# A prologue without a break in its transfers, and the softmax weighting of the row attention on GpSimd

**Profile.** The page is one execution under the profiler, slowest core; times in us unless marked ns, Lnnn a source line. Parts: engine busy times, 40 slices in busy tenths (PEclk is TensorE's granted clock), DMA queues, the critical chain, the costliest instruction groups (busy, mean ns, idle before and its releaser), DMA issues.

```text
span 748.8 us, 15845 instructions
## 1 busy us (share of the span) xinstructions
PE 672.0 (90%) x5229; PEld 622.0 (83%) x5229; DVE 499.8 (67%) x1611; ACT 379.5 (51%) x785; POOL 293.6 (39%) x204
## 2 busy tenths in 40 slices
PE   3578899999999999999999999999998677079998
PEld 2578799999999999999999999999987555068877
DVE  3585667768686776868677686867776478861156
ACT  1244455655556565555656555555442554573343
POOL 2232535645535564553556455355300501340000
PEclk9799999999999999999999999999999988689999
DMA  6964071624426163442716344260022007400012
GB/s 197 261 197 125 2 195 26 183 76 121 132 64 189 26 177 79 117 132 65 190 28 174 82 114 132 64 193 13 1 69 60 19 17 196 142 1 1 0 45 83
DMA packets 56649, 74.67 MB, mean 100 GB/s; under 512 B 5203, under 2 KB 54055, under 8 KB 56615
## 3 DMA queue, kind: packets, MB, share of 16 engines
q1 hardware_dynamic: 55239, 72.80, 35.1%
q10 hardware_dynamic: 1376, 1.42, 0.7%
HBM read 69.34 MB, written 4.85 MB: 99 GB/s over the span
## 4 chain that ended last, share of the span: by engine, by line
PE 80%; DVE 10%; DMA 3%; ACT 3%; issue 2%; SPq 1%; POOL 1%; DVEq 0%
PE ps L794 29%; PE ps L951 9%; PE ps L981 9%; PE ps L943 5%; PE ps L1229 4%; PE ps L833 3%; DMA x_raw<-in_x 2%; PE ps L857 2%; PE ps L1272 2%; PE ps L820 2%; PE ps L846 2%; PE ps L1241 2%; PE ps L868 2%; PE ps L1147 1%; PE ps L1253 1%
## 5 line engine op out<-in xcount | busy, mean ns | idle before, releaser
L469 POOL TENSOR_TENSOR x_lo<-x_raw,x_hi 128x1512 fp32r<-128x1512 f32 (+1 forms) x45 | 157.0, 3488 | 258.1 <-DVE patch L1491 107.3
L794 PE MATMUL ps<-x_hi,w_hi 128*128 128x378 f32 (+1 forms) x564 | 177.5, 359 | 10.8 <-ACT pe_t L552 10.2
L794 PE MATMUL ps<-x_lo,w_hi 128*128 128x378 f32 (+1 forms) x376 | 129.2, 344 | 0.0
L794 PE MATMUL ps<-x_hi,w_lo 128*128 128x378 f32 (+1 forms) x376 | 128.7, 342 | 0.0
L794 PEld LDWEIGHTS ps<-x_hi,w_hi 128*128 128x128 f32 x564 | 104.1, 192 | 12.9 <-issue 8.9
L1587 DVE BATCH_NORM_STATS2 stats<-tok 126x6 f32<-126x256 f32 x160 | 63.1, 420 | 52.8 <-ACT tok L608 52.8
L951 PE MATMUL ps<-qk,pe_t 128*126 128x112 f32 x640 | 83.3, 273 | 0.0
L981 PE MATMUL ps<-spread,tok 126*128 126x112 f32 (+1 forms) x640 | 79.4, 279 | 2.8 <-DVE spread L1645 2.8
L981 PEld LDWEIGHTS ps<-spread,tok 126*128 126x128 f32 x640 | 75.4, 195 | 5.7 <-DVE spread L1645 5.6
L951 PEld LDWEIGHTS ps<-qk,pe_t 128*126 128x126 f32 x640 | 77.5, 191 | 0.0
L552 ACT ACTIVATE pe_t<-ps 128x378 f32<-128x378 f32 (+1 forms) x96 | 46.2, 482 | 57.8 <-PE ps L794 57.8
(11 more groups left out here) (295 smaller groups left out, 1210.4 us busy)
## 6 DMA issues: line engine op xcount, KB each, us to landing
x_raw<-in_x SPq DMA_DIRECT2D x32, 756.0 KB
x_raw<-in_x SPq DMA_DIRECT2D x16, 792.0 KB
x_raw<-in_x SPq DMA_DIRECT2D x64, 94.5 KB
x_raw<-in_x SPq DMA_DIRECT2D x32, 112.2 KB
x_raw<-in_x SPq DMA_DIRECT2D x32, 99.0 KB
h_rows<-tower_rows SPq DMA_DIRECT2D x18, 127.0 KB
out_rows<-y_rows SPq DMA_DIRECT2D x18, 126.0 KB
tower_rows<-patch SPq DMA_DIRECT2D x16, 129.0 KB
```

The lines of the kernel that those rows point to most:

```text
L469: pool.tensor_tensor(x_lo[:, 0:KFULL, c:c + n], x_raw[:, 0:KFULL, c:c + n], x_hi[:, 0:KFULL, c:c + n].bitcast(F32), ALU.subtract).then_inc ...
L794: mm = pe.matmul(ps[:, m, 0:w], wt[:, k, P * m:P * m + P], xt[:, k, c:c + w], start=(i == 0), stop=(i == NPR - 1))
```

**Starting point.**

- median of 3 runs: 753.12 us (749.68 to 753.13)
- profiled execution: 750.3 us, its span 748.8 us
- PE busy: 672.0 us (90%)
- DVE busy: 499.8 us (67%)
- ACT busy: 379.5 us (51%)
- POOL busy: 293.6 us (39%)
- PE busy in 20 to 30 us, in 40 to 50 us: 1.97 us, 5.12 us
- DVE busy in 30 to 40, in 40 to 50, in 600 to 620 us: 9.62 us, 9.52 us, 15.26 us

**Reference program.**

```python
def _forward(pixel_values, conv_w, ...):
    pe = jax.lax.conv_general_dilated(pixel_values, conv_w, (14, 14), 'VALID', ...)
    grid = pe.reshape(b, C, h, 3, h, 3)
    red = grid.mean(axis=(3, 5)).reshape(b, C, hw).transpose(0, 2, 1)
    win = grid.transpose(0, 2, 4, 3, 5, 1).reshape(b, hw, 9, C)
    q = _ln(red, la_ln_q_g, la_ln_q_b) @ la_wq
    kv = _ln(win, la_ln_kv_g, la_ln_kv_b) @ la_wkv
    ...
    attn = softmax(einsum('bhnd,bhnkd->bhnk', q * scale, k_))
    local_out = red + einsum('bhnk,bhnkd->bhnd', attn, v_)... @ la_proj_w + la_proj_b
    gq = _ln(cls, ga_ln_q_g, ga_ln_q_b) @ ga_wq
    gkv = _ln(local_out, ga_ln_kv_g, ga_ln_kv_b) @ ga_wkv
    ...
    return concatenate([local_out @ mod_w + mod_b, cls_out], axis=1)

h = _forward(x, ...)
h = concatenate([cls_tok, h], axis=1)
n = _layernorm(h)
scores = einsum('bid,bjd->bij', n, n)
h = h + einsum('bij,bjd->bid', softmax(scores, axis=1), n)
h = h + _L0_ffn_ref(_layernorm(h), w_router, w_fc, w_gate, w_proj)
```

**Modification.** The three blocks of group 0 are issued one after the other. The scaling of the value weights and the last step of the folded keys go from VectorE to ScalarE, whose order in the prologue is new: the results of the convolution's first block are moved ahead of the rounding of block 2. The remainders of block 2 of group 0 and of block 0 of group 1 go from GpSimd to VectorE. In the row attention the multiplication of a tile by its inverted sums goes from VectorE to GpSimd, between GpSimd's normalisations.

```diff
-            load(0, 0)
-
-            sp.wait_ge(raw_in[0], RAW)
-            load(0, 1)
-            load(0, 2)
+            for j in range(NB):
+                load(0, j)
...
-            split_lo(0, 2, begun=0)
-            split_lo(1, 0, begun=2)
+            pool.wait_ge(lo_made, NB + 2)
             split_lo(1, 2)
...
+            def weight_rows(t):
+                pool.wait_ge(inverted, t + 1)
+                pool.tensor_scalar(s_slots[0:R, t % 4, :], s_slots[0:R, t % 4, :], soft2[0:R, t % 4, 2:3], None, ALU.mult)\
+                    .then_inc(weighted, 1)
+
-            for t in range(0, NT, 2):
+            for t in (0, 2, 4):
                 normal(t)
+            for t in range(LATE):
+                if t % 2 == 0 and t + 6 < LATE:
+                    normal(t + 6)
+                if t == LATE - 1:
+                    for late in (LATE, LATE + 2):
+                        normal(late)
+                weight_rows(t)
+            for t in LOTS[1]:
+                weight_rows(t)
...
-            split_hi(0, 0)
             act.dma_start(col_vectors[:, :, :], a["cols"]).then_inc(fold_in, 16)
             act.dma_start(wkv[:, :, :], mpn(a["la_wkv"])).then_inc(fold_in, 16)
...
+            def scale_values(w, f, gn):
+                for m in range(2):
+                    act.activation(f[:, m, :], w[:, m, C:2 * C], ACT.Copy, scale=cols[gn][:, m:m + 1])\
+                        .then_inc(values_scaled, 1)
+
+            def shift_keys(b, f):
+                act.wait_ge(pre_v, KEYS_FOLDED[b])
+                for hc in range(2):
+                    act.activation(f[:, hc, :], f[:, hc, :], ACT.Identity, scale=SCALE, bias=key_shift[:, b, hc:hc + 1])\
+                        .then_inc(keys_shifted, 1)
+
+            split_hi(0, 0)
+            act.wait_ge(fold_in, 48)
+            scale_values(wkv, wv_fold, "la_ln_kv_g")
             split_hi(0, 1)
+            conv_move(0, 0, 0)
+            conv_move(0, 0, 1)
+            shift_keys(0, wk_fold)
             split_hi(0, 2)
-            for n in range(4):
-                conv_move(0, 0, n)
+            act.wait_ge(class_in, 48)
+            scale_values(gwkv, gwv_fold, "ga_ln_kv_g")
+            conv_move(0, 0, 2)
+            conv_move(0, 0, 3)
             split_hi(1, 0)
             conv_move(0, 0, 4)
             conv_move(0, 0, 5)
+            shift_keys(1, gwk_fold)
...
             split_lo(0, 0)
             dve.wait_ge(masks_made, MASKS)
             dve.wait_ge(fold_in, 48)
-            scale_values(wkv, wv_fold, "la_ln_kv_g")
-            assert made == WV_SCALED
-            split_lo(0, 1)
-            dve.wait_ge(class_in, 48)
-            scale_values(gwkv, gwv_fold, "ga_ln_kv_g")
-            assert made == GWV_SCALED
             dve.wait_ge(pre, 1)
             fold_keys(0, wk_fold, "la_ln_kv_g")
+            assert made == KEYS_FOLDED[0]
+            split_lo(0, 1)
+            split_lo(0, 2)
+            dve.wait_ge(class_in, 48)
             dve.wait_ge(pre, 5)
...
             class_norm()
+            split_lo(1, 0)
...
             def invert(t):
                 dve.wait_ge(exped, t + 1)
                 dve.reciprocal(soft2[0:R, t % 4, 2:3], soft2[0:R, t % 4, 1:2]).then_inc(inverted, 1)
-                dve.wait_ge(inverted, t + 1)
-                dve.tensor_scalar(s_slots[0:R, t % 4, :], s_slots[0:R, t % 4, :], soft2[0:R, t % 4, 2:3], None,
-                                  ALU.mult).then_inc(weighted, 1)
```

More of the change, by code:

```diff
@@ L111, in tower @@
         small = sb("small", [P, 16])
+        key_shift = sb("key_shift", [P, 2, 2])
         newton = sb("newton", [P, 2, 32])
@@ L254, in tower @@
         pre, pre_v = sem("pre"), sem("pre_v")
+        values_scaled, keys_shifted = sem("values_scaled"), sem("keys_shifted")
         cls_exp, cls_moved, cls_gathered = sem("cls_exp"), sem("cls_moved"), sem("cls_gathered")
@@ L298, in tower @@
         W_SPLIT = 5
-        WV_SCALED, GWV_SCALED = 2, 4
+        KEYS_FOLDED = (3, 8)
         PRE_SETUP = 9
-        SQ_DONE = GWV_SCALED + 5 + 2 + 5 + 4 + 3
+        SQ_DONE = 3 + 2 + 3 + 4 + 3
         QHAT_DONE = SQ_DONE + 1 + 1 + NR + 3
@@ L459, in _, with split_lo @@
             assert n == MASKS
-            def split_lo(g, j, begun=None):
+            def split_lo(g, j):
                 c, n = BLKS[j]
-                if begun is None:
-                    begun = 2 * (NB * g + j - NB)
+                begun = 2 * (NB * g + j - NB - 2)
                 pool.wait_ge(lo_made, NB * g + j)
@@ L824, in query_keys @@
             def query_keys(g):
+                if isinstance(g, int) and g == 0:
+                    pe.wait_ge(keys_shifted, 2)
                 pe.wait_ge(act_front, g * AF + 3)
@@ L1032, in class_query_keys @@
             def class_query_keys():
+                pe.wait_ge(keys_shifted, 4)
                 pe.wait_ge(pre_v, GQ_DONE)
@@ L1100, in _ @@
             last.then_inc(pre, 1)
-            pe.wait_ge(pre_v, WV_SCALED)
+            pe.wait_ge(values_scaled, 2)
             value_means(0, wv_fold)
             conv_part(0, 2 * NPR + 6, 6)
-            pe.wait_ge(pre_v, GWV_SCALED)
+            pe.wait_ge(values_scaled, 4)
             value_means(1, gwv_fold)
@@ L1328, in split_lo @@
                 c, n = BLKS[j]
-                if g >= 1:
-                    dve.wait_ge(lo_made, NB * g + j)
                 dve.wait_ge(hi_made, 2 * NB * g + 2 * j + 1)
@@ L1338, in split_lo @@
                                   x_hi[END_LO:P, KFULL + 1, c:c + n].bitcast(F32), ALU.subtract).then_inc(lo_made, 1)
-            def scale_values(w, f, gn):
-                for m in range(2):
-                    first(dve.tensor_scalar(f[:, m, :], w[:, m, C:2 * C], cols[gn][:, m:m + 1], None, ALU.mult))
             def fold_keys(b, f, gn):
@@ L1349, in fold_keys @@
                 dve.wait_ge(pre_v, made)
[L1350 to L1354, removed]
+                first(dve.tensor_scalar(key_shift[:, b, :], small[:, 0:2], -SCALE / C, None, ALU.mult))
             def center_values(b, f):
+                dve.wait_ge(values_scaled, 2 * b + 2)
                 first(dve.tensor_tensor(f[:, :, :], f[:, :, :],
@@ L1375, in _ @@
             fold_keys(1, gwk_fold, "ga_ln_kv_g")
+            assert made == KEYS_FOLDED[1]
             first(dve.tensor_copy(gv_bias[:, :], ps[:, 4, 2:4]))
```

**Predicted.** TensorE was taken to bound the untouched loop, with gains only before and behind it. 753.1 us less 3 (prologue) and 1.5 (row attention) gave 748.6 us, set to 748.0 us for the profiled 750.3 us; range 742.0 to 753.0 us.

**Effect.** Run time went down by 0.65%.

| | before | after |
|---|---|---|
| median | 751.92 us (17 runs, 749.05 to 754.06) | 745.23 us (17 runs, 743.89 to 749.80) |
| ratio | 1 | 0.9935, 95% interval 0.9917 to 0.9954 |
| profiled execution | 750.3 us, span 748.8 us | 743.89 us, span 742.4 us |

The ratio is worth 4.9 us of 751.92. The times of both kernels lie in two groups some 4 us apart, and the two medians fall into different groups, so the ratio is the figure to use, not the difference of the medians or of two single traces; between the means of the lower groups it is 5.0 us, and between those of the upper ones 4.3 us.

What follows compares the result with a forecast made beforehand.

Steps and rivals of the forecast that it cites:

- The two parts of the forecast: Prologue before the loop, likeliest 3 us of gain, and row attention behind it, net 1.5 us of gain.
- lowering the start towards the one profiled execution of 750.3 us: Whole kernel: the sum of 748.6 us was set to 748.0 us because the profiled execution took 750.3 us.
- the loop passes on what the prologue wins: Loop between 60 and 560 us: untouched and bounded by TensorE, it carries the prologue's 1 to 5 us through.
- the pixels would land some 5 us sooner without the break: Prologue transfers: blocks 1 and 2 of the pixels land some 5 us sooner; block 2 had landed at 27.18 us.
- TensorE would restart at 27.4 us: Prologue: TensorE restarts 2.5 us earlier than 29.89 us, after VectorE folds keys and makes the remainder of block 1.
- VectorE's setup would bear 2.8 us more of remainder: VectorE's class setup: loses about 1.2 us of key shifts, gains 2.8 us for the remainder of block 0, group 1.
- its range of 1 to 5 us: Prologue: gain of 1 to 5 us when the loop begins.
- its likeliest 3 us: Prologue: the gain taken as likeliest when the loop begins, 3 us.
- half of VectorE's 5.5 us in the row attention counts: Row attention: VectorE loses 0.29 us for each of 19 tiles; about half lies where it sets the pace, 2.5 us.
- less 1 us at the last tiles: Row attention, last tiles: two GpSimd normalisations, 2.4 us, stand before a weighting, giving about 1 us back.
- The estimate of 0.6 us for a weighting on GpSimd: Row attention: about 0.6 us for 126 columns, estimated from GpSimd's 1.2 us for a normalisation of 256 columns.
- The way to the other side: Loop begins 2 us later, GpSimd weightings delay TensorE by 4 us over the tiles: 757 us; chance of slower 0.10.

**Why the prediction came out right, and where its steps missed.**

The forecast was 748.0 us from 753.1 us, 5.1 us or 0.68% less, within 742 to 753 us. Measured were 745.23 us at the median and a ratio of 0.9935, 4.9 us. The two parts of the forecast made 4.5 us, 3 us for the prologue and 1.5 us for the row attention; the other 0.6 us came from lowering the start towards the one profiled execution of 750.3 us, for which no step of the kernel stands. The main cause is the new prologue: with it alone, and the weighting left on VectorE, the kernel took 0.9939 of the time before (interval 0.9913 to 0.9966), 4.6 us. In time the interval is 2.6 to 6.5 us. Single traces say less: in the five of kernels with the new prologue, whole or with one piece put back, the loop began 0 to 3.9 us sooner, 2.95 us in the changed kernel's. With the weighting on GpSimd alone it took 0.9995 (0.9971 to 1.0019).

- **That the loop passes on what the prologue wins.** Right. From VectorE's first copy of the query keys, where the loop begins, to the row attention the same loop took 517.0 to 517.6 us in five traces, and 518.7 to 520.4 us in the five that had a stretch or two at TensorE's lower clock near its start. The kernel before had such a stretch, 2 us of its trace, and the changed kernel had not; this difference was not forecast, and no run shows that the change makes it.
- **That the pixels would land some 5 us sooner without the break.** Wrong: 1.0 and 1.5 us. The gap was there and was closed: the DMA share from 10 to 20 us was 0.75 before and 1.07 after. But other transfers took part of it. By the windows up to the landing of block 2, 221 GB/s for 27.18 us before and 248 GB/s for 25.72 us after, I estimate 6.0 MB and 6.4 MB moved by then; the class weights, for one, were issued at 15.46 us and no longer at 17.27 us. With the wait put back into the changed kernel block 1 landed at 20.14 us (20.22 us without the wait) and block 2 at 26.02 us, and the time was 0.9932 of before, no worse than the changed kernel's 0.9935. The unbroken transfers bring nothing that the runs can show.
- **That TensorE would restart at 27.4 us, held by VectorE and no longer by ScalarE's order.** The mechanism was right and the size short: the restart was at 26.13 us, 3.8 us sooner and not 2.5, released by VectorE's remainder (what the rounding of the pixels leaves). The forecast let VectorE fold the keys from 22.4 us on, for 2.1 us. TensorE's transposes, for which the folding waits, ended at 21.55 us, and the folding took from 21.69 to 23.22 us. In the kernel before, the 22.4 us are the end of other products behind the transposes. With nothing changed in the kernel before but ScalarE's moves put first, the restart came at 25.77 us.
- **That VectorE's setup would bear 2.8 us more of remainder, with 1.2 us of key shifts gone, a net loss of 1.6 us.** The balance had the wrong sign: from the first Newton product of the class query (steps on VectorE that work out an inverse root) to the copy of the query keys it was 19.9 us before and 18.1 us after. That product, on one column, stood in the profile with 3.28 us, and the prediction read it as the place of the chain, not as a wait. It began at 42.29 us, just after GpSimd's remainder at 41.93 us, and ended with it; with two shorter ones it held VectorE up for 4.6 us. Making the remainder on VectorE costs 2.9 us and removes that. With this one remainder put back on GpSimd the operation took 3.36 us again and the stretch 20.1 us; the time of that kernel, 0.9941 of before (0.9921 to 0.9962), does not stand clear of the 0.9935, so what this exchange is worth in the whole is seen in traces only. The key shifts lay ahead of the Newton steps (34.57 and 37.66 us), and to drop them there, with block 2's remainder made there instead, changed nothing: from TensorE's restart to the first Newton product it took 12.4 us before, and 12.4 and 12.3 us in two kernels with the new prologue in which the clock rose as soon.
- **What was left out: TensorE's clock after the restart.** The restart 3.8 us sooner became 1.1 us at the Newton steps, as TensorE ran at the lower of its two levels, 1.2 GHz, for 8.7 us from its restart, until about 35 us; in the kernel before it was 3 us, until about 33 us. How long this lasts is not the change's doing alone: the changed kernel, and the same with the wait put back between the transfers, both restart after 3.34 us of standing, and in 30 to 40 us the first had a mean clock of 0.76 and the second of 1.00. The forecast's own terms for the prologue, 2.5 us for the restart, 1.2 us for the shifts and 2.8 us back, make 0.9 us, under its range of 1 to 5 us; its likeliest 3 us was not worked out from them. The trace has 1.1 us up to the first Newton product and 1.85 us behind it, 2.95 us. That the two agree is luck.
- **That half of VectorE's 5.5 us in the row attention counts, less 1 us at the last tiles, 1.5 us net.** Right in its steps: 2.2 us were won over sixteen tiles and 1.2 us given back where two normalisations (2.44 us) delay a weighting; over the whole row attention 1.4 us between the two traces, 1.8 us between the means of five traces each. The estimate of 0.6 us for a weighting on GpSimd was measured as 0.60 us. The timed runs cannot separate this from nothing.
- **The way to the other side: a loop that begins 2 us later and 4 us of delay in the row attention, 757 us.** Neither came, and the two terms make 759.1 us from the median before, or 756.3 us from the profiled execution, not 757 us.

Inside the prologue neither main part alone shows a gain clear of the noise: ScalarE's order took 0.9985 of before (0.9963 to 1.0007), the remainders on VectorE 1.0002 (0.9976 to 1.0027), both together 0.9962 (0.9938 to 0.9985). One lets TensorE restart early; the other takes VectorE's waits out of the setup that the loop waits for. That each needs the other is argued from the traces and not shown by these times, whose intervals overlap. The 1.7 us between both together and the whole prologue lie within the intervals; whether they belong to the scalings on ScalarE, to the early issue of the folding weights or to the clock is not settled. One run speaks against reading any of it from a single trace: with the folding weights issued late the loop began at 62.2 us, as before the change, and yet the time was 0.9933 of before (0.9899 to 0.9968).

The Trainium skill, on the page "SBUF — State Buffer", section "SBUF: two separate sides", says that VectorE and GpSimd have one pair of ports in common, taken as "an exclusive lock, not a bandwidth split", by a GpSimd operation, or by a VectorE operation in a 2-port mode or with two inputs in SBUF. The traces agree: the Newton product of two SBUF operands took 3.27 us beside GpSimd's remainder of 3.62 us and 0.16 us without it.

**What to carry to other kernels.**

An operation that took twenty times as long as its twins in the same chain was a wait here: look at what the other engine does in the same microseconds before its duration goes into a sum. Work moved from GpSimd to VectorE can shorten VectorE's chain, if the small operations of the chain were standing behind it. An early restart of one engine need not pay by itself: TensorE 4.1 us sooner by ScalarE's order alone gave 0.9985 of the time before, with 1 inside the interval. Where an engine's clock changes between executions, price a change of half a per cent by timed runs of its parts, and use the trace to name the wait.

**What was unexpected of the hardware.**

- TensorE at the lower clock after a restart: the same code and the same stop of 3.34 us were followed by about 9 us at the lower level in the changed kernel and about 3 us with one remainder back on GpSimd. Between restart and first Newton product that made 15.1 us of the one and 12.4 us of the other.
- In the loop, where TensorE was busy 7.27 of 8 us, a stretch at the lower level near 98 us (mean clock 0.79 over 96 to 104 us) went with about 2 us more for the loop. Five of the ten traces had such stretches, among them the kernel before, the new prologue alone (with two) and the changed kernel with one remainder back on GpSimd; the changed kernel's trace had none. What decides it was not tried.
- VectorE's operations on one column waited up to 3.2 us for GpSimd (3.36 us in place of 0.16 us), while the one at 42.10 us of the kernel before, a scalar operation on a single tensor of one column, took 0.15 us beside the same GpSimd operation. Reading one tensor only is no protection: two scalings of 256 columns took 2.93 us in place of 0.62 us beside GpSimd's remainder of block 2.
